# Edge loop of a graph block: records once a unit, MLP rows in two transfers, gathers in natural order, and step counts turned into adjacency columns by GpSimd

**Profile.** One profiled execution on the slowest core, in us unless ns is written; L12 is line 12 of the kernel. 1 busy time (PEld: TensorE's weight loads), 2 busy tenths in 40 slices (PEclk: granted clock), 3 DMA queues, 4 the chain that ended last, 5 costly groups with the idle time before them and its releaser, 6 DMA issues.

```text
span 2243.1 us, 43899 instructions
## 1 busy us (share of the span) xinstructions
PE 2080.1 (93%) x13564; PEld 1484.8 (66%) x13565; DVE 1321.5 (59%) x2651; ACT 1053.2 (47%) x2327; POOL 523.9 (23%) x579
## 2 busy tenths in 40 slices
PE   7899899999999998799999999999599999989998
PEld 4444344444444437588888888888388888778886
DVE  3211888888888886655555555555612346544444
ACT  6531333333333333277777777767143222464443
POOL 3102565656556554300000000002200000210000
PEclk9999999999999999699999999999799999989999
DMA  6643677777777777455603420042700200210000
GB/s 216 223 169 97 173 212 209 206 211 207 208 215 206 205 232 313 151 204 194 245 19 123 154 78 19 19 168 70 275 14 10 85 20 19 80 71 10 10 10 18
DMA packets 158587, 301.04 MB, mean 134 GB/s; under 512 B 44829, under 2 KB 86566, under 8 KB 153911
## 3 DMA queue, kind: packets, MB, share of 16 engines
q1 hardware_dynamic: 112645, 159.13, 20.7%
q0 software_dynamic: 37552, 134.10, 20.1%
q10 hardware_dynamic: 8322, 6.89, 0.9%
HBM read 245.88 MB, written 54.17 MB: 134 GB/s over the span
## 4 chain that ended last, share of the span: by engine, by line
PE 65%; issue 13%; DVE 6%; another core or an unknown queue 6%; ACT 3%; POOL 3%; DMA 2%; POOLq 2%; ACTq 0%; DVEq 0%
PE psum L2583 14%; PE psum L2722 6%; PE psum L2755 4%; PE psum L2628 4%; PE psum L2573 4%; PE psum L2574 3%; PE psum L2575 3%; PE psum L2619 3%; PE psum L2437 3%; POOL big_b L1052 3%; PE psum L2659 3%; PE psum L2649 3%; PE psum L2400 2%; PE psum L2299 2%
## 5 line engine op out<-in xcount | busy, mean ns | idle before, releaser
L1052 POOL DMA_INDIRECT big_b<-sender_table,wide x360 | 360.4, 1001 | 284.2 <-issue 223.2
L2437 PEld LDWEIGHTS psum<-big_b,wide 128*32 128x32 f32 x3600 | 164.8, 109 | 258.9 <-issue 212.9
L2437 PE MATMUL psum<-big_b,wide 128*32 128x256 f32 (+2 forms) x3600 | 303.7, 388 | 34.4 <-issue 34.0
L1259 ACT ACTIVATE wide<-wide 128x290 bf16<-128x290 f32 x360 | 165.2, 528 | 291.0 <-remote 227.7
L2583 PEld LDWEIGHTS psum<-xn_T,big_b 128*128 128x128 f32 x2048 | 261.9, 191 | 21.2 <-issue 3.2
L2583 PE MATMUL psum<-xn_T,big_b 128*128 128x128 f32 x2048 | 265.0, 275 | 0.0
L2400 PE MATMUL psum<-w_mlp,wide 64*128 64x512 f32 x728 | 206.8, 645 | 7.4 <-DVE big_b L1746 3.1
L1922 DVE TENSOR_TENSOR w_lo<-wide,w_hi 128x512 fp32r<-128x512 f32 x184 | 127.5, 693 | 117.8 <-ACT w_hi L1359 117.8
L2573 PE MATMUL psum<-w_hi,hid_hi 128*128 128x512 f32 x368 | 175.5, 477 | 12.3 <-DVE w_lo L1922 7.2
L1746 DVE TENSOR_TENSOR big_b<-big_b,psum 128x768 f32<-128x768 f32 x180 | 171.0, 950 | 0.0
L1745 DVE TENSOR_TENSOR big_b<-big_b,psum 128x768 f32<-128x768 f32 x180 | 170.3, 946 | 0.0
(11 more groups left out here) (458 smaller groups left out, 3666.9 us busy)
## 6 DMA issues: line engine op xcount, KB each, us to landing
big_a<-in_L_ffn_W SPq DMA_DIRECT2D x12, 2048.0 KB, 11.3
big_b<-in_L_ffn_W SPq DMA_DIRECT2D x12, 2048.0 KB, 13.7
wide<-in_L_ffn_W SPq DMA_DIRECT2D x8, 2048.0 KB, 23.7
wide<-edge_hidden SPq DMA_DIRECT2D x182, 64.0 KB
edge_hidden<-wide SPq DMA_DIRECT2D x21, 512.0 KB, 3.0
tokens_sorted<-zeros SPq DMA_DIRECT2D x29, 256.0 KB
adj_dram<-big_a SPq DMA_DIRECT2D x1, 6400.0 KB, 22.3
xn_T<-tokens_sorted POOLq DMA_DIRECT2D x25, 256.0 KB, 2.9
```

What stands on the lines that cost most here:

```text
L1052: nc.gpsimd.indirect_dma_start(out=sent[q if into is None else into][:, j, :], out_offset=None, in_=sender_table, in_offset=bass.IndirectO ...
L1259: last = nc.scalar.activation(hot_step[q][:, j, :, :], block_steps[k], ACT.Sign, bias=record[q][:, j, Y + 1:Y + 2])
L2437: return nc.tensor.matmul(msg_psum[k].rearrange("p (c u) -> p c u", u=MUL)[bands[g], cols, :], hot_y[q][:, j, y, :], p[:, of, :], start=Fa ...
```

**Old kernel.**

- time before, median of 3: 2248.77 us (2246.25 to 2248.95)
- profiled execution: 2244.86 us, span 2243.1 us
- TensorE matmuls busy: 2080.1 us, 93%
- TensorE weight loads: 1484.8 us, 66%
- VectorE busy: 1321.5 us, 59%
- ScalarE busy: 1053.2 us, 47%
- GpSimd busy: 523.9 us, 23%
- gathers (L1052), 360: 360.4 us on GpSimd, 1001 ns each
- scatter matmuls (L2437), 3600: 303.7 us, 388 ns each

**Reference program.**

```python
tpw = h @ W_mlp4 / jnp.sqrt(...)              # h: the edge MLP's third layer, 64 wide
w1, w2, w3, w4 = jnp.split(tpw, 4, axis=-1)   # 4 x 128
s0 = x0[sender]
s1 = x1[sender]
p1 = w1 * s0 * y0
p2 = (w2 * s0)[:, :, None] * y1[:, None, :]
p3 = w3[:, :, None] * s1 * y0[:, None, :]
p4 = w4 * jnp.einsum('eum,em->eu', s1, y1) / SQRT3
m0 = jnp.concatenate([p1, p4], axis=-1)
m1 = jnp.concatenate([p2, p3], axis=1)
msg0 = jax.ops.segment_sum(m0, receiver, num_segments=num_nodes)
msg1 = jax.ops.segment_sum(m1, receiver, num_segments=num_nodes)
...
msg = h[src] * norm[:, None]                  # layer 1, with edge_index and self loops
out = jax.ops.segment_sum(msg, dst, num_segments=n)
```

**Modification.** The four record loads of a unit become one load of all its records, into one of two sets of buffers used by alternate blocks, guarded by the last use of that set. The four loads of MLP rows become two, each for a pair of tiles. GpSimd issues the gathers of unit s in the order q = 0 to 3 within unit s, without first gathers ahead of the loop and without unused ones behind it. The subtraction that makes adjacency columns, one for each block, moves from VectorE's stream to GpSimd's, where it follows the gathers of the block.

```diff
-        record = [edge_space2.take(2 * REC).rearrange("p (j k) -> p j k", j=2) for q in range(HALVES)]
+        unit_record = [edge_space2.take(HALVES * 2 * REC) for k in range(2)]
+        record = [[unit_record[k][:, q * 2 * REC:(q + 1) * 2 * REC].rearrange("p (j k) -> p j k", j=2) for q in range(HALVES)]
+                  for k in range(2)]
...
-            def hidden_load(q, s, x):
-                sp.wait_ge(weights_done, s * 4 + q + 1)
-                sp.sem_inc(loop_entered, 1)
-                sp.dma_start(h3_slot[q], edge_hidden[q % 2, :, :, x].rearrange("h c x -> (h c) x"))\
-                    .then_inc(half_loaded[q], 16)
-
-            def record_load(q, s, x):
-                sp.wait_ge(gathered[q], s * 32)
-                sp.sem_inc(loop_entered, 1)
-                sp.wait_ge(hot_y_ready, s * 4 + q + 1)
-                sp.wait_ge(step_ready, s * 4 + q + 1)
-                sp.sem_inc(loop_entered, 1)
-                sp.dma_start(record[q].rearrange("p j k -> p (j k)"),
-                             record_rows[x, record_cols(q)]).then_inc(record_loaded[q], 16)
+            def record_load(k, s, x0):
+                seen = sp.snap(last_use[k], min_val=0, max_val=NB * EDGE_UNITS)
+                sp.wait_ge(products_done, seen * 4 + 8)
+                sp.wait_ge(step_ready, seen * 4 + 8)
+                sp.sem_inc(loop_entered, 1)
+                sp.wait_ge(record_loaded, s * 16)
+                sp.sem_inc(loop_entered, 1)
+                sp.dma_start(unit_record[k].rearrange("p (c k) -> p c k", c=2),
+                             record_rows[bass.ds(x0, 2 * P), :].rearrange("(c p) k -> p c k", p=P)).then_inc(record_loaded, 16)
+                sp.reg_mov(last_use[k], s)
+
+            def hidden_load(c, s, x):
+                sp.wait_ge(weights_done, s * 4 + 2 * c + 2)
+                sp.sem_inc(loop_entered, 1)
+                sp.dma_start(h3_pair[c], hidden_cols[:, :, x]).then_inc(pair_loaded[c], 16)
...
-            pool.wait_ge(first_records_loaded, 32)
-
-            for q in range(HALVES):
-                if q >= 2:
-                    pool.wait_ge(gathered[q - 2], 32)
-                gather(q, [src_ids[:, j:j + 1] for j in range(2)], q % 2)
-            for q in range(2):
-                pool.wait_ge(gathered[q + 2], 32)
-                gather(q, [first_record[q][:, j, REC - 1:REC].bitcast(I32) for j in range(2)])
             pool.wait_ge(records_ready, 1)
-            pool.wait_ge(layer_done[0], TURNS)
+            for layer in (0, 2):
+                pool.wait_ge(layer_done[layer], TURNS)
...
-            with pool.Fori(0, NB) as b:
+
+            def block_gathers(b, k):
                 with pool.Fori(0, block_units(pool, b)) as u:
                     s = next_step(pool, step)
+                    pool.wait_ge(record_loaded, s * 16 + 16)
                     for q in range(HALVES):
-                        ahead = (q + 2) % HALVES
-                        pool.wait_ge(record_loaded[ahead], s * 16 + (q + 2) // HALVES * 16)
-                        pool.wait_ge(products_done, s * 4 + q + 3)
-                        pool.wait_ge(adjacency_counted, s * 4 + q + 3)
+                        pool.wait_ge(products_done, s * 4 + q + 1)
+                        pool.wait_ge(adjacency_counted, s * 4 + q + 1)
                         pool.sem_inc(loop_entered, 1)
-                        gather(ahead, record_senders(ahead))
+                        for j in range(2):
+                            nc.gpsimd.indirect_dma_start(
...
+            def adjacency_turned(k, count, cols):
+
+                pool.wait_ge(adj_flushed, count)
+                pool.wait_ge(adj_turned, count)
+                nc.gpsimd.tensor_tensor(adj_T[:, :, cols], adj_stage[k][:, :, 1:], adj_stage[k][:, :, 0:STEPS - 1], ALU.subtract)\
+                    .then_inc(adj_turned, 1)
+
+            with pool.Fori(0, NB // 2) as i:
+                block_gathers(i * 2, 0)
+                adjacency_turned(1, i * 2 + 2, bass.ds(pool.snap(col_before, min_val=0, max_val=(NB - 2) * BLOCK), BLOCK))
+                block_gathers(i * 2 + 1, 1)
+                adjacency_turned(0, i * 2 + 3, bass.ds(i * (2 * BLOCK), BLOCK))
+                pool.reg_mov(col_before, i * (2 * BLOCK) + BLOCK)
...
-            s = act.snap(last_unit[0], min_val=1, max_val=NB * EDGE_UNITS)
-            for q in range(2):
-                act.wait_ge(gathered[q], s * 32 + 64)
-            act.sem_inc(loop_entered, 1)
...
             with dve.Fori(0, NB // 2) as i:
-                block_work(i * 2)
-                adjacency_turned(1, i * 2 + 2, bass.ds(dve.snap(col_before, min_val=0, max_val=(NB - 2) * BLOCK), BLOCK))
-                block_work(i * 2 + 1)
-                adjacency_turned(0, i * 2 + 3, bass.ds(i * (2 * BLOCK), BLOCK))
-                dve.reg_mov(col_before, i * (2 * BLOCK) + BLOCK)
...
+                block_work(i * 2, 0)
+                block_work(i * 2 + 1, 1)
...
             pe.wait_ge(span_ready, 1)
+            pe.wait_ge(pair_loaded[0], 16)
             for q in range(2):
-                pe.wait_ge(half_loaded[q], 16)
                 tile_weights(q)
...
-                        pe.wait_ge(gathered[q], s * 32 + 32)
+                        pe.wait_ge(gathered[q], s * 32)
...
-                        pe.wait_ge(half_loaded[ahead], s * 16 + (q + 2) // HALVES * 16)
+                        if q % 2 == 0:
+                            pe.wait_ge(pair_loaded[ahead // 2], s * 16 + (q + 2) // HALVES * 16)
```

More of the change, by code:

```diff
@@ L259, in graph_block_kernel @@
         h3_slot = [wide[:, H3_OUT + q * P:H3_OUT + (q + 1) * P] for q in range(HALVES)]
+        h3_pair = [wide[:, H3_OUT + 2 * c * P:H3_OUT + (2 * c + 2) * P].rearrange("p (q x) -> p q x", q=2) for c in range(2)]
         h3_out = [wide[:, a * 2 * TURN_UNITS * P:(a + 1) * 2 * TURN_UNITS * P].rearrange("p (q x) -> p q x", q=2) for a in range(RING)]
@@ L273, in graph_block_kernel @@
         src_ids = first_space.take(PER_ROW).bitcast(I32)
-        first_record = [first_space.take(2 * REC).rearrange("p (j k) -> p j k", j=2) for q in range(2)]
         edge_space3 = Space(big_b[:, NT * NP - HALVES * 2 * 8 * MUL:])
@@ L365, in graph_block_kernel @@
         h3_stored = [sem(f"h3_stored{a}") for a in range(RING)]
-        first_records_loaded = sem("first_records_loaded")
-        half_loaded = [sem(f"half_loaded{q}") for q in range(HALVES)]
-        record_loaded = [sem(f"record_loaded{q}") for q in range(HALVES)]
+        pair_loaded = [sem(f"pair_loaded{c}") for c in range(2)]
+        record_loaded = sem("record_loaded")
         records_ready = sem("records_ready")
@@ L804, in _ @@
             record_rows = edge_records.rearrange("(x j) k -> x (j k)", j=J)
-            def record_cols(q):
-                return slice(q % 2 * 2 * REC, (q % 2 + 1) * 2 * REC)
             hidden_cols = edge_hidden.rearrange("q h c x -> (h c) q x")
@@ L830, in _ @@
                         .then_inc(records_stored, 16)
[L831 to L834, removed]
-                    for q in range(2):
-                        sp.dma_start(first_record[q].rearrange("p j k -> p (j k)"),
-                                     record_rows[bass.ds(first, P), record_cols(q)]).then_inc(first_records_loaded, 16)
                 for tile in zero_tiles[n - LATE::TURNS - LATE] if n >= LATE else []:
@@ L840, in _ @@
                         .then_inc(tokens_zeroed, 16)
-            def hidden_load(q, s, x):
-                sp.wait_ge(weights_done, s * 4 + q + 1)
+            last_use = [sp.alloc_register(f"sp_last_use{k}") for k in range(2)]
+            def record_load(k, s, x0):
+                seen = sp.snap(last_use[k], min_val=0, max_val=NB * EDGE_UNITS)
+                sp.wait_ge(products_done, seen * 4 + 8)
+                sp.wait_ge(step_ready, seen * 4 + 8)
                 sp.sem_inc(loop_entered, 1)
-                sp.dma_start(h3_slot[q], edge_hidden[q % 2, :, :, x].rearrange("h c x -> (h c) x"))\
-                    .then_inc(half_loaded[q], 16)
-            def record_load(q, s, x):
-                sp.wait_ge(gathered[q], s * 32)
+                sp.wait_ge(record_loaded, s * 16)
                 sp.sem_inc(loop_entered, 1)
-                sp.wait_ge(hot_y_ready, s * 4 + q + 1)
-                sp.wait_ge(step_ready, s * 4 + q + 1)
+                sp.dma_start(unit_record[k].rearrange("p (c k) -> p c k", c=2),
[3 more added lines that the diff above has]
+                sp.wait_ge(weights_done, s * 4 + 2 * c + 2)
                 sp.sem_inc(loop_entered, 1)
-                sp.dma_start(record[q].rearrange("p j k -> p (j k)"),
-                             record_rows[x, record_cols(q)]).then_inc(record_loaded[q], 16)
+                sp.dma_start(h3_pair[c], hidden_cols[:, :, x]).then_inc(pair_loaded[c], 16)
+            sp.wait_ge(span_ready, 1)
+            sp.wait_ge(records_stored, 16)
+            sp.sem_inc(record_loaded, 16)
             for a in range(RING):
@@ L860, in _, with block_loads @@
```

(57 more changed lines are left out.)

**Forecast.** The prediction took TensorE to bound the edge loop, 45 units of 13.28 us. Gains of 4.5 + 1.5 + 3.5 - 0.5 = 9 us gave 2240 us, within 2210 to 2254 (faster 0.67, within 0.2% 0.17, slower 0.16).

**Outcome.** New time over old: 1.0239, so slower.

| | before | after |
|---|---|---|
| median | 2246.47 us (10 runs) | 2298.88 us (9 runs) |
| ratio to before | | 1.0239, 95% interval [1.0225, 1.0252] |
| profiled execution | 2244.86 us | 2294.74 us, span 2293.0 us |
| first clearing to second (block 0) | 16.4 us | 23.6 us |
| second clearing to last (43 blocks) | 575.69 us, 13.39 each | 618.91 us, 14.39 each |

The kernel became slower by 2.4%. One of the nine executions after the change took 10172.38 us and counts as slow; the ratio leaves it out, and the other eight lie between 2296.01 and 2306.65 us. The table follows TensorE's clearing of its message sum, once a block (the earlier trace rows show two of them before). The two profiled spans differ by 49.9 us: 0.3 us ahead of the loop, 7.2 us in the first block, 43.2 us in the next 43 blocks, and 0.8 us given back behind them.

What follows compares the result with a forecast made beforehand.

Steps and rivals of the forecast that it cites:

- GpSimd can do it in its idle slot: Edge loop: the subtraction, 45 times 0.44 us = 20 us on VectorE, is off the path and fits GpSimd's 1.76 us idle.
- The rival that the prediction named: Edge loop: subtraction on GpSimd delays the next gather by 0.6 us or more, slows VectorE; 13 us, 2255 us; slower 0.16.
- TensorE sets the pace in the kernel before: Edge loop: TensorE bounds each of 45 units at 13.28 us; VectorE and GpSimd have slack.
- the earlier loads gained nothing: Edge loop: earlier records and gathers only lengthen waits that are already slack, so they gain nothing.
- the dropped waits of TensorE: Edge loop: TensorE drops two waits and some register arithmetic a unit, gaining 0.1 us of 13.28 us, 4.5 us in all.
- The larger gain that it thought possible: Scatter in the edge loop: TensorE's pauses might shrink with the instruction stream; half of them is some 30 us.
- The first gathers issued before the loop: Loop entry: the first gathers are issued before the loop is entered, gaining about 1.5 us.
- The end of the loop: Loop end: dropping two unused gathered tiles returns about 3.5 us of VectorE's 3.11 us wait, less 0.5 us for the last subtraction.

**Why the prediction was wrong.**

**The cause of the measured outcome.** The change made the kernel 2.4% slower because it put a wait on ScalarE into the stream that issues the gathers. After a unit's gathers GpSimd stands still until ScalarE has copied out the step counts of the block before, and only then issues the gathers of the next unit. The wait alone, with no operation behind it, on a kernel that had everything else of the change but kept the subtraction on VectorE, took the time from 0.9984 to 1.0231 of the time before. The same subtraction on GpSimd applied to a block whose counts had long been copied out brought the changed kernel from 1.0239 to 1.0029 of the time before.

The copy itself also came late, and the wait seems to need that. Counted from the clearing of the next block's sum, ScalarE started its copy of the counts 1.9 us later in the kernel before and 4.3 us later in the changed kernel (medians of 44 blocks). In the kernel before, the clearing at 504.35 was followed by this copy:

```profile
506.29 0.39 ACT L1269 ACTIVATE wide<-psum 128x290 f32<-128x290 f32 x1
```

An estimate from the block cleared at 506.01: a copy that started 1.9 us later and took 0.4 us would have ended at 508.3, ahead of GpSimd's last gather at 508.56, and there would have been no wait. Lateness alone costs little: with the subtraction back on VectorE the copy starts 3.5 us after the clearing, in the kernel before with only the subtraction moved 4.8 us after it, and these two took 0.9984 and 1.0027 of the time before. Why it comes late is open, and no run brought it forward.

**The step that failed: "GpSimd can do it in its idle slot".** The forecast saw 1.76 us of idle time on GpSimd and 0.44 us of work, and counted the move as free. It didn't ask what the work waits for, nor where in the new order of the gathers it lands. It read the idle time as a wait for TensorE's count; the row names no semaphore ("issue"), and by the code a gather waits there for its buffer's last products and count, so the idle time belongs to a certain tile and is not free at any place of the stream. In the order before, an iteration of GpSimd ends with a gather for the second tile of the next unit. Its buffer comes free well inside the next block, and by then the counts have been copied out: the subtraction moved alone, in the old order, cost 0.27% and met no wait on ScalarE in the loop. In the natural order an iteration ends with the fourth tile, whose buffer comes free just before the block's sum is complete, ahead of ScalarE's copy. Two parts of the change that are harmless or nearly so apart (0.9984 without the move of the subtraction, 1.0027 with that move alone) cost 2.4% together.

**How 21 waits of about 2 us become 43 us.** Over 43 blocks the trace after has 44.7 us of waiting at the subtraction. The gathers behind it leave late, and VectorE waits for gathered rows for 56.6 us instead of 10.0 us. TensorE waited for VectorE's products once before (0.3 us) and does so seven times after (5.8 us); the rest of its added idle time has no releaser in the profile. In all, its idle time grew from 39.5 to 63.1 us. The other 19.6 us of the 43.2 us are the same matmuls running longer. In this stretch the clock was at 2.4 GHz before but for one piece of 3.4 us; after, it was at 1.2 GHz in eleven pieces, 44 us together, which withholds up to 22 us. The two figures agree, but the busy time isn't exact to a few us: kernels with a clock of 1.00 had 530.5 us (subtraction back on VectorE), 536.2 us (before) and 539.8 us (subtraction one block later) of it. What TensorE did before such a piece: in the 3 us ahead of the fall at 493.01 it paused for 0.87 and 1.02 us; yet from 518 to 521 it was busy for 1.07 us of 3 and the clock stayed at 1.00. The Trainium skill, "TensorE: Matmul & The Clock Gate", section "What's actually happening", says that "the default state is throttled, and activity releases the throttle". The trace agrees as far as it goes: without the stalls, with the subtraction on VectorE, the clock is back at 1.00.

**The rival that the prediction named** had the right place and the wrong mechanism. It let the subtraction delay the next gather by its own duration and slow VectorE beside it, at 0.3 us a unit. A price of about that size exists, some 6 to 10 us where the rival had 13 (which on its 2240 us gives 2253, not the 2255 it says): on GpSimd, without the wait, the subtraction costs 0.27% in the kernel before and, one block late in the changed kernel, 0.45% over the one on VectorE. GpSimd takes 0.65 us for what VectorE did in 0.44 us. VectorE's receiver one-hots, which read two operands from SBUF, take at most 0.36 us each before and up to 1.3 us in the changed kernel with a subtraction beside them. With the subtraction one block later they take up to 0.88 us, and their mean in the loop is 433 ns, against 346 ns with the subtraction on VectorE. Over 322 of them that is 28 us of VectorE, more than the 18 us of subtraction that were taken off it. In that kernel 85 of the 360 one-hots took over 0.4 us, and 84 of these overlapped a subtraction. The products, with one operand in PSUM, stayed at 944 to 948 ns, also where they overlapped one. The Trainium skill, "SBUF — State Buffer", section "SBUF: two separate sides", calls the port pair that the two engines share an exclusive lock, taken by a VectorE operation with two SBUF inputs against a GpSimd operation that reads SBUF, and held for a whole instruction. By that rule just these one-hots would be held up, and the trace agrees on which are held. It doesn't on how long: in the changed kernel one-hots were lengthened by up to 0.95 us, and the subtraction lasts 0.65 us. Whether this lengthening, or GpSimd's own 0.65 us, makes the 6 to 10 us is not shown.

**TensorE sets the pace in the kernel before: borne out,** as far as the runs go. With the earlier records and the two transfers in, and VectorE's relief taken away (the subtraction back on VectorE) a block took 13.45 us against 13.39 us. So the earlier loads gained nothing, as forecast. But the 0.1 us a unit that the prediction gave to the dropped waits of TensorE, 4.5 us in all, doesn't show in the blocks either; two profiles from different chips can't exclude it. The larger gain that it thought possible, 30 us for half of the pauses in the scatter, had no room: TensorE's whole idle time in the 43 blocks before was 39.5 us.

**The first gathers issued before the loop: wrong in sign.** The prediction gave 1.5 us for it; the first block lost 7.2 us. TensorE waited 6.75 us at its start, and its clock was at half from 240.43 to 250.67, where it was full before. The old kernel's first gathers went out ahead of the loop. The new ones go through the same waits as all others, and two of those open only when TensorE and VectorE have done the last work that stands ahead of the edge loop: TensorE's grant of the gather buffers, and VectorE's clearing of the buffers into which ScalarE copies the step counts. With the grant moved up but the second gate left, the first block still took 23.4 us. With the second gate gone (the subtraction back on VectorE) it took 21.1 us, and with both gone the first gather started 38 us earlier, the block took 13.6 us, and the kernel 0.9963 of the time before.

**The end of the loop: wrong cause.** The prediction blamed the two tiles gathered for nothing for VectorE's 3.11 us wait and gave 3.5 us for their removal. They are gone, the wait is 4.76 us, and behind the last clearing only 0.8 us came back.

```profile
880.83 1.53 SPq L885 DMA_DIRECT2D xn_T<-msg_dram  x3
...
882.32 1.00 POOL L1068 DMA_INDIRECT big_b<-sender_table,wide  x1 [0.30 <-issue]
...
891.77 0.69 DVE L1739 TENSOR_TENSOR big_b<-psum,big_b 128x512 f32<-128x512 f32 x1 [4.76 <-DMA big_b<-sender_table,wide]
```

The last gather's rows arrive 9.4 us after it starts (882.32 to 891.77), as before the change (9.2 us, 828.16 to 837.36). In both kernels the loads of three tiles of messages are issued 1.2 to 1.5 us ahead of it. All eight kernels fit this. In six of them the message loads are issued 1.2 to 2.5 us ahead of the last gather, and the last tile's products start 9.2 to 10.0 us after the gather, with a wait of 1.1 to 4.8 us; two of the six gather unused tiles and four don't. In the other two the message loads happen to come 1.6 and 2.0 us behind the last gather, and the products start 6.9 and 7.1 us after it, with at most 0.12 us of waiting. One of these two is the kernel with both gates gone:

```profile
831.15 1.00 POOL L1068 DMA_INDIRECT big_b<-sender_table,wide  x1 [0.30 <-issue]
...
833.16 1.27 SPq L885 DMA_DIRECT2D xn_T<-msg_dram  x3
...
838.24 0.69 DVE L1723 TENSOR_TENSOR big_b<-psum,big_b 128x512 f32<-128x512 f32 x1
```

So the message loads are the likelier competitor, and the 3.5 us for the unused gathers find no support; no run moved either alone.

**What to carry to other kernels.**

Before work is moved to an engine that looks idle, ask what that work waits for and what stands behind it in the new stream: a stream that issues the gathers holds back every gather behind one wait. If the work has slack, do it one round later, on data that is surely ready; that took back 2.1 of 2.4% here. Parts of a change that reorder a stream and parts that add a wait to it must be judged together, and what ran ahead of a loop before must be checked for the gates that it now passes.

**What the runs showed of the hardware.**

- A GpSimd subtraction of 128 x 280 floats took 0.65 us (VectorE: 0.44 us) and stretched a VectorE scalar_tensor_tensor with two SBUF operands beside it from 0.35 us to as much as 1.3 us, by more than its own duration, while tensor_tensor with an operand in PSUM stayed at 0.95 us.
- After 6.75 us of waiting, four matmuls that otherwise take 1.13 us took 2.08 us, at a granted clock of 0.50. VectorE's 23 waits for gathered rows, of at most 3.3 us, went with eleven falls of TensorE's clock to 1.2 GHz and a mean of 0.96 instead of 1.00 over the stretch; TensorE was busy for 19.6 us more, nearly half of the loss in the loop.
- ScalarE's copies began 1.6 us after the clearing of the next sum before (505.92 against 504.35), and 4.2 us after it with the change (510.24 against 506.01). What delays the steps that it does ahead of these copies is not settled; with the subtraction on VectorE they are late too.
- The rows of the loop's last gather came 9.2 to 10.0 us after its start where three loads of messages were issued just ahead of it, and within 7.1 us where those came behind it.
